# A fused Perceiver layer on one core: new orders of the steps on each engine, two evictions joined on VectorE, and one more row for VectorE in the third evaluation

**Profile.** The page is one execution under the profiler, slowest core; times in us unless marked ns, Lnnn a source line. Parts: engine busy times, 40 slices in busy tenths (PEclk is TensorE's granted clock), DMA queues, the critical chain, the costliest instruction groups (busy, mean ns, idle before and its releaser), DMA issues.

```text
span 575.4 us, 13879 instructions
## 1 busy us (share of the span) xinstructions
PE 485.2 (84%) x4732; PEld 381.8 (66%) x4732; DVE 351.9 (61%) x1449; ACT 344.4 (60%) x1097; POOL 175.5 (31%) x285
## 2 busy tenths in 40 slices
PE   8647888799879879869887966879999997999995
PEld 4424564576566467457556645658888996999994
DVE  2588778768768958876877898974246431111111
ACT  1478698789788968977977896764234310111110
POOL 4412511602602432251260252623123531222222
PEclk9875899989889889898988966779999998999999
DMA  9200360100010010029920000230489541693221
GB/s 294 60 6 1 131 219 1 48 12 1 2 47 10 2 48 12 0 57 320 307 59 2 10 1 2 86 97 10 158 283 322 140 110 40 183 310 57 38 38 20
DMA packets 38216, 50.99 MB, mean 89 GB/s; under 512 B 3936, under 2 KB 31840, under 8 KB 38144
## 3 DMA queue, kind: packets, MB, share of 16 engines
q1 hardware_dynamic: 20560, 21.38, 12.8%
q10 hardware_dynamic: 12800, 19.60, 10.1%
q0 software_dynamic: 4784, 9.12, 6.8%
HBM read 34.35 MB, written 15.74 MB: 87 GB/s over the span
## 4 chain that ended last, share of the span: by engine, by line
PE 44%; ACT 18%; DVE 16%; POOL 12%; issue 6%; DMA 1%; POOLq 0%; SPq 0%; DVEq 0%; ACTq 0%
ACT junk L745 13%; PE bank L1271 8%; PE bank L1281 7%; PE bank L585 4%; POOL guess L1005 4%; PE bank L566 4%; PE bank L1425 4%; DVE st_scores L881 3%; ACT scores L680 3%; PE bank L517 2%; PE bank L536 2%; DVE junk L897 2%; POOL a L1041 2%; PE bank L1436 2%; PE bank L551 2%
## 5 line engine op out<-in xcount | busy, mean ns | idle before, releaser
L745 ACT ACTIVATE junk<-scores,u_it 128x256 bf16<-128x256 f32 x415 | 204.8, 499 | 29.3 <-POOL u_it L1009 14.8
L897 DVE SCALAR_TENSOR_TENSOR junk<-scores,u_it,blank 128x256 bf16<-128x256 f32 x225 | 98.5, 491 | 0.0
L745 ACT ACTIVATION_READ_ACCUMULATOR junk<-scores,u_it 128x1 f32 x415 | 79.3, 191 | 0.0
L1287 ACT ACTIVATE scores<-bank 128x512 f32<-128x512 f32 x24 | 14.3, 597 | 78.3 <-PE bank L1271 78.3
L1055 PE MATMUL bank<-wk,ident 128*128 128x512 f32 x60 | 41.2, 816 | 9.6 <-ACT scores L680 9.6
L881 DVE BATCH_NORM_STATS2 st_scores<-scores 128x6 f32<-128x256 f32 x128 | 43.2, 410 | 9.2 <-ACT scores L680 9.2
L1036 POOL TENSOR_TENSOR e<-a,mx 128x1024 f32<-128x1024 f32 x8 | 15.2, 1900 | 92.1 <-DVE mx L853 92.1
L1323 POOL DMA_INDIRECT out<-xn,token x12 | 18.6, 1552 | 74.8 <-DVE xn L1316 74.8
L435 POOL TENSOR_SCALAR ve<-mv 128x1 f32<-128x1 f32 x24 | 4.9, 204 | 118.9 <-DVE mv L429 118.2
L566 PE MATMUL bank<-aT,vz 128*32 128x64 f32 x1024 | 36.1, 224 | 3.0 <-DVE aT L821 2.6
L536 PE MATMUL bank<-q_bd,kT 32*128 32x128 f32 x512 | 24.3, 340 | 16.6 <-ACT aT L688 13.2
(11 more groups left out here) (195 smaller groups left out, 1035.1 us busy)
## 6 DMA issues: line engine op xcount, KB each, us to landing
lists<-blank SPq DMA_DIRECT2D x1, 9540.0 KB, 36.6
ctxT<-in_ctxT SPq DMA_DIRECT2D x8, 512.0 KB, 4.3
wup<-in_upT ACTq DMA_DIRECT2D x4, 1024.0 KB, 5.1
wdn<-in_downT ACTq DMA_DIRECT2D x4, 1024.0 KB, 8.6
wup<-in_upT POOLq DMA_DIRECT2D x2, 1024.0 KB, 9.1
wdn<-in_downT POOLq DMA_DIRECT2D x2, 1024.0 KB, 12.2
scores<-in_upT ACTq DMA_DIRECT2D x2, 1024.0 KB, 5.5
scores<-in_downT ACTq DMA_DIRECT2D x2, 1024.0 KB, 8.4
```

Of the source, the lines that this page charges most:

```text
L745: last = act.activation(junk[:, b, j, :], s_sb[i][:, b, j, :], ACT.Relu, bias=u_it[:, it, b, j:j + 1], accum_out=f_it[:, it, b, j:j + 1])
L897: last = dve.scalar_tensor_tensor(out=junk[:, b, j, :], in0=s_sb[i][:, b, j, :], scalar=u_it[:, it, b, j:j + 1], in1=zeros, op0=ALU.add, o ...
```

**Starting point.**

| | before |
| --- | --- |
| time, median of 3 runs | 572.0 us (569.64 to 575.1) |
| time of the profiled execution, and its span | 577.32 us, 575.4 us |
| busy: TensorE / VectorE / ScalarE / GpSimd | 485.2 / 351.9 / 344.4 / 175.5 us |
| granted TensorE clock, mean | 0.912 of full speed |
| one pass in the middle (from one `klT` eviction to the one three passes later, 184.25 to 327.65 us, by three) | 47.8 us |
| one row of an evaluation: ScalarE (L745) / VectorE (L897) | 499 / 491 ns |
| rows of an evaluation per middle tile: ScalarE / VectorE | 11 / 5 |
| granted clock 136 to 328 us / 328 to 376 us / 420 to 470 us | 0.93 / 0.70 / 1.00 |
| TensorE busy in the last 105 us (470 to 575 us) | 94.8 us |

**Reference program.**

```python
def sparsemax(x):
    x = x - jnp.max(x, axis=-1, keepdims=True)
    zs = -jnp.sort(-x, axis=-1)
    ...
    cssv = jnp.cumsum(zs, axis=-1) - 1.0
    support = zs > cssv / rho
    k = jnp.maximum(jnp.sum(support, axis=-1, keepdims=True), 1)
    tau = jnp.take_along_axis(cssv, k - 1, axis=-1) / k.astype(x.dtype)
    return jnp.clip(x - tau, 0.0)
...
scores = jnp.einsum('bhqd,bhkd->bhqk', qh, kh) * scale      # cross attention
out = jnp.einsum('bhqk,bhkd->bhqd', sparsemax(scores), vh)
...
k_lat = k @ W_lat.T + b_lat                                  # windowed attention
v_lat = v @ W_lat.T + b_lat
attn = jax.nn.softmax(jnp.einsum('bhsd,bhswd->bhsw', q, k_lat[:, :, widx, :]) * scale, axis=-1)
out = jnp.einsum('bhsw,bhswd->bhsd', attn, v_lat[:, :, widx, :])
...
top_w, top_idx = jax.lax.top_k(jax.nn.softmax(x_flat @ router_w + router_b, axis=-1), TOP_K)
for e in range(E):                                           # experts
    h = jax.nn.gelu(x_flat @ expert_up[e].T, approximate=False)
    output = output + comb[:, e:e + 1] * (h @ expert_down[e].T)
```

**Patch.**

`ORDER`, `HEAD` and `DRAIN` are written anew for all engines. The step `qkv` becomes `qkv0` and `qkv1`; the eviction of the local values (`v2T`), two instructions of ScalarE before, becomes one of VectorE. In the third evaluation (`it` 2) of the tiles 1 to 6 VectorE takes six rows and ScalarE ten, instead of five and eleven. Of the warm matmuls in the steady passes `warm_scores3` and `warm_windows` go, and `warm_norm` is added ahead of the transposes of the first layer norm. In the diff the drain is cut to the first two lines of each engine.

```diff
--- before.py
+++ after.py
@@ -50,20 +50,23 @@
     return list(zip(ends, ends[1:]))
 
 
-def dve_rows(t):
+MORE_ROWS = (2,)
+
+
+def dve_rows(t, it):
 
     if t == 0:
         return [range(0, 4), range(8, 10), range(10, 12)]
-    return [range(*x) for x in thirds(0, ROWS.get(t, COMMON))]
-
-
-def act_rows(t):
+    return [range(*x) for x in thirds(0, ROWS.get(t, COMMON + (it in MORE_ROWS)))]
+
+
+def act_rows(t, it):
 
     if t == 0:
         return [range(4, 8), range(12, 14), range(14, 16)]
-    if ROWS.get(t, COMMON) == 5:
+    if ROWS.get(t, COMMON + (it in MORE_ROWS)) == 5:
         return [range(5, 8), range(8, 12), range(12, 16)]
-    return [range(*x) for x in thirds(ROWS[t], BT * NJ)]
+    return [range(*x) for x in thirds(ROWS.get(t, COMMON + (it in MORE_ROWS)), BT * NJ)]
 
 
 MAX_BLOCKS = 2 * B * L // P + E - 1
@@ -75,37 +78,36 @@
 
 HEAD = {
     "PE": """
-        F:stats:0 F:norm:0 F:queries:0 F:keys0:0 F:keys1:0 F:scores0:0 F:scores1:0 F:scores2:0 F:scores3:0 F:stats:1 F:v0:0
-        F:v1:0 F:norm:1 F:queries:1 F:keys0:1 F:keys1:1 F:scores0:1 F:scores1:1""",
+        F:stats:0 F:norm:0 F:queries:0 F:keys0:0 F:keys1:0 F:scores0:0 F:scores1:0 F:scores2:0 F:scores3:0 F:v0:0 F:v1:0
+        F:stats:1 F:norm:1 F:queries:1 F:keys0:1 F:keys1:1 F:scores0:1 F:scores1:1""",
     "ACT": """
         F:stats:0 F:norm:0 F:keys0:0 F:keys1:0 F:scores0:0 F:scores1:0 F:scores2:0 F:scores3:0 M:sums00:0 M:sums01:0
-        M:sums02:0 F:stats:1 F:norm:1 M:sums10:0 M:sums11:0 M:sums12:0 M:sums20:0 M:sums21:0 M:sums22:0 F:keys0:1 F:keys1:1
-        M:sums30:0 F:scores0:1 F:scores1:1 M:sums31:0 M:sums32:0 F:scores2:1 F:scores3:1""",
+        M:sums02:0 F:stats:1 M:sums10:0 M:sums11:0 F:norm:1 M:sums12:0 M:sums20:0 M:sums21:0 M:sums22:0 F:keys0:1 F:keys1:1
+        F:scores0:1 F:scores1:1 M:sums30:0 M:sums31:0 M:sums32:0 F:scores2:1 F:scores3:1""",
     "DVE": """
-        F:stats:0 F:norm:0 F:queries:0 F:start0a:0 F:start0b:0 F:start1a:0 F:start1b:0 F:v0:0 F:stats:1 M:sums00:0 F:norm:1
-        M:sums01:0 M:sums02:0 M:update0:0 F:v1:0 M:sums10:0 M:sums11:0 M:sums12:0 F:queries:1 M:update1:0 M:sums20:0
-        M:sums21:0 M:sums22:0 M:update2:0 M:sums30:0 M:sums31:0 M:sums32:0 F:start0a:1 F:start0b:1 M:update3:0 F:start1a:1
-        F:start1b:1 M:sums40:0 M:sums41:0 M:sums42:0 M:update4:0 M:general:0""",
+        F:stats:0 F:norm:0 F:queries:0 F:start0a:0 F:start0b:0 F:start1a:0 F:start1b:0 M:sums00:0 M:sums01:0 M:sums02:0
+        F:stats:1 M:update0:0 F:v0:0 F:v1:0 F:norm:1 M:sums10:0 M:sums11:0 M:sums12:0 M:update1:0 F:queries:1 M:sums20:0
+        M:sums21:0 M:sums22:0 M:update2:0 M:sums30:0 M:sums31:0 M:sums32:0""",
     "POOL": """
-        F:stats:0 F:xb:0 F:start0:0 F:start1:0 F:stats:1 F:xb:1""",
+        F:stats:0 F:xb:0 F:start0:0 F:start1:0 F:stats:1""",
 }
 
 ORDER = {
     "PE": """
-        F:scores2+ F:warm_scores3+ F:scores3+ F:stats C:logits+ B:warm_flag1 B:warm_flag2 B:warm_flag3 C:turn2 F:v0+
-        C:attend2a C:attend2b B:flag B:again0 F:v1+ B:tau B:weights0 F:norm B:again1 B:weights1 F:queries B:attend C:proj
-        B:out F:keys0 F:keys1 B:norm2 C:router B:qkv F:scores0 F:scores1 B:latent B:warm_windows B:windows""",
+        F:scores2+ F:scores3+ B:warm_flag2 B:warm_flag3 C:logits+ B:warm_flag1 C:turn2 F:v0+ B:flag F:stats C:attend2a
+        C:attend2b F:v1+ B:again0 B:tau B:weights0 F:warm_norm F:norm B:again1 B:weights1 F:queries C:proj B:attend B:out
+        F:keys0 F:keys1 B:norm2 C:router B:qkv0 B:qkv1 B:latent F:scores0 F:scores1 B:windows""",
     "ACT": """
-        M:sums40+ M:sums41+ M:sums42+ C:turn2 C:attend2 M:sums00 M:sums01 M:sums02 F:stats B:weights0 F:norm M:sums10
-        B:weights1 M:sums11 M:sums12 B:attend M:sums20 M:sums21 M:sums22 B:norm2 F:keys0 F:keys1 C:router M:sums30 B:qkv
-        B:latent F:scores0 F:scores1 M:sums31 M:sums32 F:scores2 F:scores3 B:exp2""",
+        B:exp2+ M:sums40+ M:sums41+ M:sums42+ C:turn2 M:sums00 F:stats M:sums01 C:attend2 M:sums02 B:weights0 F:norm
+        M:sums10 B:weights1 M:sums11 M:sums12 B:attend M:sums20 M:sums21 M:sums22 B:norm2 F:keys0 F:keys1 C:router M:sums30
+        M:sums31 B:latent F:scores0 F:scores1 F:scores2 F:scores3 M:sums32""",
     "DVE": """
-        F:v0+ F:stats B:check B:tau M:sums00 F:norm B:weights0 M:sums01 M:sums02 M:update0 F:v1+ B:weights1 M:sums10
-        M:sums11 M:sums12 F:queries M:update1 C:proj B:out M:sums20 C:norm3 B:norm2 M:sums21 M:sums22 M:update2 B:qkv
-        M:sums30 M:sums31 B:latent M:sums32 B:windows F:start0a F:start0b M:update3 B:sum2 C:logits F:start1a F:start1b
-        M:sums40 M:sums41 M:sums42 M:update4 M:general""",
+        F:start0a+ F:start0b+ M:update3+ B:sum2+ C:logits+ F:start1a+ F:start1b+ M:sums40+ M:sums41+ M:sums42+ F:stats
+        M:update4+ M:general+ M:sums00 B:check M:sums01 B:tau F:norm M:sums02 B:weights0 M:update0 F:v0+ F:v1+ B:weights1
+        M:sums10 M:sums11 M:sums12 F:queries C:proj M:update1 M:sums20 B:out M:sums21 C:norm3 B:norm2 M:sums22 M:update2
+        B:qkv0 B:qkv1 M:sums30 B:latent M:sums31 M:sums32 B:windows""",
     "POOL": """
-        C:router+ F:start0+ F:start1+ F:stats C:logits+ C:proj B:out F:xb B:windows B:sum2""",
+        B:out+ B:windows+ C:router+ B:sum2+ F:xb+ F:start0+ C:logits+ F:start1+ F:stats C:proj""",
 }
 ORDER = {engine: [tuple(x.split(":")) for x in text.split()] for engine, text in ORDER.items()}
 HEAD_PASSES = 2
@@ -113,39 +115,40 @@
 
 DRAIN = {
     "PE": """
-        F:scores2:7 F:scores3:7 C:logits:4 F:v0:7 C:turn2:5 F:v1:7 C:attend2a:5 C:attend2b:5 B:flag:6 B:again0:6 B:tau:6
-        B:weights0:6 R:rank:0 B:again1:6 B:weights1:6 C:proj:5 B:attend:6 B:out:6 C:router:5 B:norm2:6 B:qkv:6 E:turn:0
...
+        F:scores2:7 F:scores3:7 F:v0:7 F:v1:7 C:logits:4 C:turn2:5 B:warm_flag1:6 B:flag:6 C:attend2a:5 C:attend2b:5
+        B:again0:6 B:tau:6 B:weights0:6 B:again1:6 B:weights1:6 R:rank:0 B:attend:6 B:out:6 C:proj:5 B:norm2:6 C:router:5
...
     "ACT": """
-        M:sums40:6 M:sums41:6 M:sums42:6 C:turn2:5 C:attend2:5 M:sums00:7 M:sums01:7 R:exp:0 B:weights0:6 M:sums02:7
-        M:sums10:7 M:sums11:7 M:sums12:7 B:weights1:6 M:sums20:7 M:sums21:7 M:sums22:7 B:attend:6 M:sums30:7 M:sums31:7
...
+        B:exp2:5 M:sums40:6 M:sums41:6 M:sums42:6 C:turn2:5 R:exp:0 C:attend2:5 B:weights0:6 M:sums00:7 M:sums01:7
+        M:sums02:7 B:weights1:6 M:sums10:7 M:sums11:7 M:sums12:7 B:attend:6 M:sums20:7 M:sums21:7 M:sums22:7 M:sums30:7
...
     "DVE": """
-        F:v0:7 F:v1:7 M:sums00:7 B:check:6 B:tau:6 R:greatest:0 M:sums01:7 M:sums02:7 R:choose:0 M:update0:7 B:weights0:6
-        M:sums10:7 R:place:0 M:sums11:7 M:sums12:7 M:update1:7 B:weights1:6 C:proj:5 M:sums20:7 M:sums21:7 M:sums22:7
...
+        F:start0a:7 F:start0b:7 M:update3:6 B:sum2:5 F:v0:7 C:logits:4 F:start1a:7 M:sums40:6 M:sums41:6 M:sums42:6
+        R:greatest:0 M:update4:6 M:general:6 F:v1:7 B:check:6 F:start1b:7 B:tau:6 M:sums00:7 M:sums01:7 B:weights0:6
...
     "POOL": """
-        C:router:4 F:start0:7 F:start1:7 C:logits:4 C:logits:5 C:logits:6 C:logits:7 R:send0:0 R:send1:0 R:send2:0
-        R:send3:0 R:send4:0 C:proj:5 B:out:6 C:router:5 B:windows:6 B:sum2:6 E:add:0 C:proj:6 B:out:7 C:router:6 E:add:1
...
+        B:out:5 C:router:4 C:logits:4 C:logits:5 C:logits:6 B:windows:5 B:sum2:5 F:start0:7 F:start1:7 F:xb:7 R:send0:0
+        R:send1:0 R:send2:0 R:send3:0 R:send4:0 C:logits:7 C:proj:5 B:out:6 B:windows:6 C:router:5 B:sum2:6 B:out:7
...
 }
 
 
@@ -155,7 +158,7 @@
     "scores0": {"s0": 0, "s1": 1}, "scores1": {"s2": 2, "s3": 3}, "scores2": {"s4": 0, "s5": 1},
     "scores3": {"s6": 2, "s7": 3}, "weights0": {"t0": 4, "t1": 5, "t2": 6, "t3": 7},
     "weights1": {"t4": 4, "t5": 5, "t6": 6, "t7": 7}, "attend": {"av": 4}, "out": {"wo": 5},
-    "norm2": {"x2T": 6}, "qkv": {"qk": 7, "v": 4}, "latent": {"kl": 5, "vl": 6},
+    "norm2": {"x2T": 6}, "qkv0": {"qk": 7}, "qkv1": {"v": 4}, "latent": {"kl": 5, "vl": 6},
     "windows": {"l0": 7, "l1": 4, "l2": 5, "l3": 6}, "turn2": {"u0": 4, "u1": 5, "u2": 6, "u3": 7},
     "attend2a": {"av2": 6}, "proj": {"pr": 6}, "router": {"x3T": 5}, "logits": {"rt": 4},
     "flag": {"fl": 3}, "tau": {"uT": 3},
@@ -173,6 +176,16 @@
     return [(stage, step, int(t)) for stage, step, t in (x.split(":") for x in text.split())]
 
 
+def listed(text):
+
+    return [(stage, step, int(t)) for stage, step, t in (x.split(":") for x in text.split())]
+
+
 def plan(engine):
 
     whole = [(stage, step.strip("+"), p - lag(stage, step)) for p in range(HEAD_PASSES, T) for stage, step in ORDER[engine] if p >= lag(stage, step)]
@@ -191,8 +204,7 @@
     return WHERE[name, t][1] + 1
 
 
-WARM = {"warm_scores3": ("s7", 1), "warm_flag1": ("fl", 1), "warm_flag2": ("fl", 1), "warm_flag3": ("fl", 1),
-        "warm_windows": ("l0", 1), "warm_norm": ("xnT", 1)}
+WARM = {"warm_flag1": ("fl", 1), "warm_flag2": ("fl", 1), "warm_flag3": ("fl", 1), "warm_norm": ("xnT", 1)}
 
 FIRST_ZEROS = 4
 STARTS = 4
@@ -576,15 +588,15 @@
```

(89 more changed lines are left out.)

**After the run.** Change in run time: +5.9%.

The kernel after took 604.3 us (median of 4 runs, 604.16 to 608.12), and the kernel before 570.9 us (569.64 to 575.1) beside it: the ratio is 1.059, with a 95% interval of 1.052 to 1.066. The change costs 33 us, or 5.9%.

What follows compares the result with a forecast made beforehand. It took a loop of evaluations, each waiting for the previous update, to bound the six middle passes. Gains of 0.6 and 0.45 us a pass gave 6.3 us, less about 0.5 in the drain: 572 - 6 = 566 us, 557 to 575 (8 in 10).

Steps and rivals of the forecast that it cites:

- a loop of evaluations: Middle passes: no engine fills the 47.8 us; evaluations each wait for the previous update, with other stages' evictions and matmuls between.
- The new orders themselves: Middle passes: the rewritten orders of steps on the engines, counted as 0 because their sign was held unreadable.
- Half of ScalarE's relief: Middle passes: two evictions and one row leave ScalarE, 1.2 us a pass, of which half, 0.6 us, was counted.
- The sixth row: Middle passes: one row of about 0.5 us goes from ScalarE to VectorE, counted at about 0.25 us a pass.
- The clock: Second recomputation of the scores: a new warm matmul in TensorE's gap before it saves half of 0.9 us, 0.45 a pass.
- Behind 420 us TensorE alone sets the time: After the six middle passes: TensorE alone sets the time, and its work there does not change.
- half a microsecond in the drain: Drain: the change disturbs it by about half a microsecond, taken off the 6.3 us gain.
- The rival: Windowed attention runs at half clock and VectorE's longer queue delays updates: 1 us a pass lost, 578 us; slower by over 1%: 0.12.

**Why the prediction was wrong.**

**The cause.** ScalarE's new steady order puts the eviction of the windowed attention's result (`o2T`) behind seven rows of the first evaluation, which wait for GpSimd's guess. TensorE needs that bank for the next recomputation of the scores, and from there a loop closes: guess, rows, `o2T`, recomputation, weights, windows, the two large products on GpSimd, next guess. With this one step put back the kernel took 583.5 us instead of 604.3, and its middle pass 47.5 us instead of 51.8. The same step moved in the kernel before, and nothing else, made 604.1 us out of 573.7. The second cause is the drain: four pairs of weight loads in a row hold ScalarE for 15 us while an eviction of the last tile (`klT`), which its windows need, waits. With those put back alone the kernel took 595.7 us, and with both 574.4, like the kernel before (ratio 1.002, 0.999 to 1.005).

The trace of the kernel after shows the step that waits: a bank that was full at 208.99 us was emptied at 212.84, behind rows of another stage, although nothing else kept it. The Trainium skill, *PSUM — Partial Sum Buffer*, section "Engine vs sequencer instructions", says: "ScalarE/VectorE/GpSimdE queues are strict FIFO." The trace agrees.

**"What bounds it is a loop of evaluations, each waiting for the update before it."** Half right. The chain of waits did pass through ScalarE's rows, but also through the back stages and GpSimd's guess. Had that loop been followed from stage to stage, each step of ScalarE's new order could have been asked what it waits for and who waits for it.

**"The new orders themselves I count as 0, since their sign cannot be read from the rows of before."** This step failed. The pass grew by 4.0 us, from 47.8 to 51.8, and with the one step put back it took 47.5: that step alone costs 4.3 us a pass. The sign could have been read. The timeline of the kernel before has

```profile
202.98 0.38 ACT L726 ACTIVATE o2T<-bank 128x256 f32<-128x256 f32 x1 [1.60 <-PE bank L636]
205.94 0.20 POOL L1009 TENSOR_TENSOR u_it<-guess 128x8 f32<-128x8 f32 x1 [0.18 <-POOL guess L1008]
```

So `o2T` was evicted at 202.98 us, the guess of the second batch was ready at 206.14, and the diff puts the first behind rows that need the second. With that step alone moved in the kernel before, `o2T` came 29.0 us behind the tile's `xn2T` instead of 23.9, 5.1 us later, and the pass grew by 5.3.

**Half of ScalarE's relief, 0.6 us a pass.** With the order of `o2T` and of the loads put back, ScalarE is busy 1.0 us less a pass (39.05 instead of 40.0; 1.2 was reckoned), and VectorE 0.3 us more (0.9 was reckoned). All the rest of the change together, relief, clock and orders, then gives 0.4 us a pass (47.8 to 47.4), where 1.05 was counted. The sixth row is 0.34 of it (47.71 to 47.37 us with and without), somewhat more than the 0.25 counted for it. That leaves less than 0.1 us for the two evictions and the clock, which were counted at 0.8.

**The clock, 0.45 us a pass.** Each pass recomputes the scores in two halves, and the second had run at half clock before. It went to the full clock, from 2.09 to 1.17 us. But the late `o2T` leaves TensorE idle for 2.55 us ahead of the first half, which went from 1.17 to 1.92, and the weights behind it take 2.09. The half clock moved and did not go away. With `o2T` put back both halves take 1.17 us, and still hardly any of it shows in the pass: the size of this term was wrong too, or another of the new orders takes it back, which no run separates.

**"Behind 420 us TensorE alone sets the time, and that work does not change", and half a microsecond in the drain.** This failed too. The expert loop takes 96.5 us, much as before (95.8), but it begins at 506.0 us instead of 479.6, and 11.8 us of that arise between the last tile's `xn2T` and the loop. TensorE stood idle there from 442 to 450 us, waiting for ScalarE. The full diff has the loads 4, 5 and 6 ahead of the step that evicts `klT`; with the loads put back the stretch fell from 72.8 to 65.5 us.

**The rival, 578 us by cold matmuls and a fuller VectorE.** It was on the right side for the wrong reason. The turn of the windowed weights did fall to half clock (3.59 instead of 1.91 us), but filling that gap with warm matmuls brought it back to 1.91 and made the kernel slower, 623.8 us. VectorE's added row made the pass shorter.

**What to carry to other kernels.**

In a kernel whose engines run in fixed orders, read a reordering step by step: for each eviction that moves back, what do the steps now ahead of it wait for, and which matmul waits for its bank; if the answer closes a loop, its length is the pass. Equal or better busy sums say nothing about that. Keep transfers out of a row on an engine that has evictions due: put each one behind the step that the critical chain needs.
